# Layer 0: finer waits for the scores, a new order of rotations and masks on VectorE, and binary weights as plain signs

**Trace summary.** One profiled execution on the slowest core, in us unless ns is written; L12 is line 12 of the kernel. 1 busy time (PEld: TensorE's weight loads), 2 busy tenths in 40 slices (PEclk: granted clock), 3 DMA queues, 4 the chain that ended last, 5 costly groups with the idle time before them and its releaser, 6 DMA issues. The chain is left out here.

```text
span 1621.3 us, 39869 instructions
## 1 busy us (share of the span) xinstructions
PE 1464.4 (90%) x12452; PEld 1282.6 (79%) x12453; DVE 1008.3 (62%) x2288; ACT 635.3 (39%) x1413; POOL 469.7 (29%) x708
## 2 busy tenths in 40 slices
PE   0699999999999999999996999766699999999898
PEld 0588888888888888888885788644599999999787
DVE  5488787887878878788783489322244444444355
ACT  1244344443444434444342223211244444444365
POOL 2112121222212222122121067672133333333332
PEclk9999999999999999999998899899799999999999
DMA  8123332323323233232332433999611111111176
GB/s 258 41 71 78 89 91 73 88 75 88 92 73 88 75 88 91 74 88 75 88 91 80 142 113 118 314 361 303 182 49 47 48 47 46 49 46 49 36 240 177
DMA packets 180979, 175.13 MB, mean 108 GB/s; under 512 B 25687, under 2 KB 155482, under 8 KB 180698
## 3 DMA queue, kind: packets, MB, share of 16 engines
q1 hardware_dynamic: 156474, 142.80, 31.0%
q0 software_dynamic: 8448, 17.58, 3.0%
q10 hardware_dynamic: 16016, 14.23, 2.8%
HBM read 84.45 MB, written 48.12 MB: 82 GB/s over the span
## 5 line engine op out<-in xcount | busy, mean ns | idle before, releaser
L737 DVE TENSOR_TENSOR probs<-bank_s,decay 128x768 f32<-128x768 f32 x256 | 233.0, 951 | 7.2 <-PE bank_s L509 6.5
L509 PE MATMUL bank_s<-q_roped,k_roped 64*128 64x256 f32 (+1 forms) x2048 | 204.8, 340 | 14.5 <-DVE q_roped L751 14.5
L1359 POOL DMA_INDIRECT scratch_shares<-slot_result,slot_home x136 | 130.2, 957 | 297.4 <-DVE slot_home L1335 292.5
L509 PEld LDWEIGHTS bank_s<-q_roped,k_roped 64*128 64x128 f32 x2048 | 168.8, 189 | 46.3 <-issue 21.5
L521 PE MATMUL bank_av<-probs,v_rows 128*64 128x256 f32 (+1 forms) x2048 | 195.8, 334 | 0.2 <-ACT attn_outT L632 0.2
L632 ACT ACTIVATE attn_outT<-bank_av 128x512 f32<-128x512 f32 x128 | 76.7, 599 | 253.4 <-PE bank_av L521 253.4
L521 PEld LDWEIGHTS bank_av<-probs,v_rows 128*64 128x64 f32 x2048 | 127.6, 137 | 53.2 <-issue 1.4
L1338 DVE TENSOR_TENSOR slot_rowsT_low<-bank_rowsT,slot_rowsT_high 128x128 fp32r<-128x128 f32 x136 | 39.7, 292 | 208.8 <-ACT slot_rowsT_high L1314 208.8
L1310 ACT ACTIVATE silu_a<-bank_a 128x448 f32<-128x448 f32 x136 | 74.0, 544 | 220.9 <-PE bank_g L1267 220.9
L628 ACT ACTIVATE head_rows<-bank_q 128x512 f32<-128x512 f32 x160 | 95.7, 598 | 161.3 <-PE bank_q L488 139.1
L446 POOL TENSOR_SCALAR ln_var_eps<-ln_mean_var 128x2 f32<-128x2 f32 x64 | 14.3, 223 | 483.2 <-issue 269.2
(11 more groups left out here) (267 smaller groups left out, 3277.1 us busy)
## 6 DMA issues: line engine op xcount, KB each, us to landing
head_turned<-head_rows SPq DMA_DIRECT2D x640, 64.0 KB, 2.0
toeplitz<-scratch_kpad SPq DMA_DIRECT2D x24, 1024.0 KB, 10.8
scratch_slot_in<-zero_rows SPq DMA_DIRECT2D x34, 264.0 KB, 2.8
slot_rows<-scratch_slot_in SPq DMA_DIRECT2D x136, 66.0 KB, 1.8
taps_then_toeplitz<-scratch_kpad SPq DMA_DIRECT2D x8, 1024.0 KB, 11.2
expert_shares<-scratch_shares SPq DMA_DIRECT2D x32, 256.0 KB, 4.1
x<-in_x SPq DMA_DIRECT2D x8, 512.0 KB, 7.3
scratch_x2T<-x2T SPq DMA_DIRECT2D x32, 128.0 KB, 1.8
```

The costliest lines, as they stand in the source:

```text
L509: last = t.matmul(bank_s[j][:, h, c * S:c * S + S - c * P], kf[par][r, u // 2, c * P:(c + 1) * P], qs[u][r, j, c * P:S], start=True, stop= ...
L737: v.tensor_tensor(pp[u % 2][:, j], bank_s[j][:, :, 0:SCW], decay[:, 2 * u + j], ALU.mult).then_inc(mask_ready, 1)
L1359: g.indirect_dma_start(d["shares"], bass.IndirectOffsetOnAxis(ap=home[at][:, 0:1], axis=0), orow[ring][:], None).then_inc(stored[ring], 16)
```

**Starting point.**

| what | value |
|---|---|
| time, median of 3 | 1623.12 us |
| profiled execution: its time, its span | 1623.25 us, 1621.3 us |
| mean granted TensorE clock | 0.982 |
| PE busy, whole span | 1464.4 us (90%) |
| DVE busy, whole span | 1008.3 us (62%) |
| PE busy from 400 to 600 us (layer 0) | 197.14 of 200 us |
| DVE busy from 400 to 600 us | 158.82 of 200 us |
| ACT busy from 400 to 600 us | 88.32 of 200 us |
| start of the output sum (L783) in two sequences that follow each other | 402.76 us, 428.08 us |

**Computes.**

```python
xn = _layernorm(x)
x = x + _L0_attn_ref(xn, Wq, Wk, Wv, Wo) + _L0_ffn_ref(xn, w1, b1, w2, b2)
# attention: 16 heads of 64, 4 key/value heads; q and k rotated
x1, x2 = jnp.split(x, 2, axis=-1)
return x * cos + jnp.concatenate([-x2, x1], axis=-1) * sin
...
scores = jnp.einsum('bhtd,bhsd->bhts', qi, ki) * mask
o = jnp.einsum('bhts,bhsd->bhtd', scores, vi) + ...
# feed-forward
alpha = jnp.mean(jnp.abs(w), axis=1, keepdims=True)
bw = alpha * jnp.sign(w)
h = jax.nn.gelu(jnp.einsum('bsd,hd->bsh', x, bw1) + b1, approximate=False)
out = jnp.einsum('bsh,dh->bsd', h, bw2) + b2
```

**Patch.** Scores wait for the mask of each bank by itself instead of both masks of the quarter before. On DVE the join of the last query item stands ahead of the output sum instead of behind the third mask, and the join of the next sequence's first queries stands between the two halves of the last mask. The first feed-forward layer multiplies by bare signs in two matmuls per block; alpha is applied as the scale of the Gelu. The setup makes signs alone for the first matrix, and scales the second in one instruction instead of four.

```diff
@@ setup_block, DVE
                 step(v.tensor_scalar(ta[:], src, 0.0, None, ALU.is_gt))
                 step(v.tensor_scalar(tb[:], src, 0.0, None, ALU.is_lt))
-                step(v.tensor_tensor(ta[:], ta[:], tb[:], ALU.subtract))
-                for c in range(HB):
-                    a = alpha[:, c:c + 1] if m == 0 else alpha[:, HB:HB + 1]
-                    q = slice(c * P, (c + 1) * P)
-                    step(v.scalar_tensor_tensor(tb[:, q], ta[:, q], a, src[:, q], ALU.mult, ALU.subtract))
-                v.tensor_tensor(bw[:, m, :], tb[:], src, ALU.add).then_inc(s_bw, 1)
+                if m == 0:
+                    v.tensor_tensor(bw[:, m, :], ta[:], tb[:], ALU.subtract).then_inc(s_bw, 1)
+                else:
+                    step(v.tensor_tensor(ta[:], ta[:], tb[:], ALU.subtract))
+                    step(v.scalar_tensor_tensor(tb[:], ta[:], alpha[:, HB:HB + 1], src, ALU.mult, ALU.subtract))
+                    v.tensor_tensor(bw[:, m, :], tb[:], src, ALU.add).then_inc(s_bw, 1)
@@ layer0_block, PE
-                reach(pe, mask_ready, 2 * n)
                 for j in range(2):
+                    reach(pe, mask_ready, 2 * n - 1 + j)
...
-                    last = product(bank[:, c * S:(c + 1) * S], bw1h[:, rows], bw1l[:, rows], xnTh[par][:], xnTl[par][:])
+                    out = bank[:, c * S:(c + 1) * S]
+                    t.matmul(out, sign1T[:, rows], xnTh[par][:], start=True, stop=False)
+                    last = t.matmul(out, sign1T[:, rows], xnTl[par][:], start=False, stop=True)
@@ layer0_block, ACT
-                            last = a.activation(gh[:, k, :], (m1, m0)[half][:, c * S:(c + 1) * S], ACT.Gelu, bias=b1[:, k:k + 1])
+                            last = a.activation(gh[:, k, :], (m1, m0)[half][:, c * S:(c + 1) * S], ACT.Gelu, bias=b1[:, k:k + 1],
+                                                scale=alpha[:, k:k + 1])
@@ layer0_block, DVE
-            parts = ((wk, wkh, wkl), (wv, wvh, wvl), (wq, wqh, wql), (w["bw1T"], bw1h, bw1l))
+            parts = ((wk, wkh, wkl), (wv, wvh, wvl), (wq, wqh, wql))
...
-            def mask(b, u):
+            def mask(b, u, pairs=(0, 1)):
                 n = QUARTERS * b + u
-                for j in range(2):
+                for j in pairs:
...
                     cosine(q_item(b, 3), slot_of(par, 4), qs[3])
+                    join(q_item(b, 3), slot_of(par, 4), qs[3], landed(b, par, 4))
                 if prev:
...
                 if cur:
                     mask(b, 2)
-                    join(q_item(b, 3), slot_of(par, 4), qs[3], landed(b, par, 4))
...
                 if cur:
-                    mask(b, 3)
+                    mask(b, 3, pairs=(0,))
                 if nxt:
                     join(q_item(b + 1, 0), slot_of(nb, 1), qs[0], landed(b + 1, nb, 1))
+                if cur:
+                    mask(b, 3, pairs=(1,))
+                if nxt:
                     cosine(q_item(b + 1, 1), slot_of(nb, 2), qs[1])
```

More of the change, by code:

```diff
@@ L98, in layer0_loads @@
     wv = flat[0][:, at:at + NKV * HD]
-    at += NKV * HD
-    w["bw1T"] = flat[0][:, at:at + HID]
     w["wtap"] = flat[1][:, 0:TAPS * CH].rearrange("p (k h) -> p k h", k=TAPS)
@@ L140, in setup_block @@
         ta, tb = sb("sign_pos", [P, HID]), sb("sign_neg", [P, HID])
-        alpha = sb("alpha", [P, HB + 1])
+        alpha = w["alpha"]
         bw = sb("bw_rows", [P, 2, HID])
@@ L202, in _ @@
             act.wait_ge(s_turn, 1)
-            nc.scalar.activation(w["bw1T"], pt[0][:], ACT.Copy).then_inc(s_cp, 1)
+            nc.scalar.activation(w["sign1T"][:], pt[0][:], ACT.Copy).then_inc(s_cp, 1)
             act.wait_ge(s_turn, 2)
@@ L295, in layer0_block @@
         wq, wqh, wql, wk, wkh, wkl, wv, wvh, wvl, wo, rope_c, rope_s, decay, b1, b2, gate, rmsw, ident, flip, rownum = w["layer0"]
-        bw1h, bw1l = w["bw1h"], w["bw1l"]
+        sign1T, alpha = w["sign1T"], w["alpha"]
         loads, s_w, s_x = w["layer0_loads"], w["s_weights"], w["s_x"]
@@ L1539, in build_program @@
         with ExitStack() as first:
-            w["bw1h"] = first.enter_context(nc.sbuf_tensor("bw1T_high", [P, HID], F32R))
-            w["bw1l"] = first.enter_context(nc.sbuf_tensor("bw1T_low", [P, HID], F32R))
+            w["sign1T"] = first.enter_context(nc.sbuf_tensor("sign1T", [P, HID], F32R))
+            w["alpha"] = first.enter_context(nc.sbuf_tensor("alpha", [P, HB + 1], F32))
             w["bw2T"] = first.enter_context(nc.sbuf_tensor("bw2T", [P, HID], F32))
```

**Outcome.** The edit cost 1.7% of the run time.

The changed kernel takes 1651.99 us (median of 4 runs, 1648.12 to 1653.98) against 1624.17 us for the kernel before (median of 4, 1620.96 to 1625.47): ratio 1.0171, 95% interval 1.0147 to 1.0196. It is slower by 27.8 us. The profiled execution took 1648.12 us (span 1645.5 us, granted clock 0.982 as before).

What follows compares the result with a forecast made beforehand. VectorE's stretch, with TensorE's work outside it, was taken to set the period: 1.8 us lost, 0.9 returned, 0 to 0.3 more waiting, taken as +0.85 us for 31 sequences, 26 us, less perhaps 1 for setup: 1648 us, range 1630 to 1664.

Steps and rivals of the forecast that it cites:

- VectorE's stretch sets the period: Layer 0: VectorE's 11.04 us from output sum to next queries' rotation, with TensorE's work outside it, set the 25.4 us period.
- TensorE's saved work only becomes waiting: First feed-forward layer: a third fewer products, at most 1.1 us per sequence, beside VectorE's stretch, only makes TensorE wait longer.
- goes on 1.8 us later: Last queries' rotation, ahead of the output sum: VectorE stands for its transfers until about 404.6 instead of 402.76, 1.8 us lost.
- returns 0.9 us: Half mask moved behind the next queries' rotation: takes 0.91 us, half of 1.82, out of VectorE's stretch.
- the next queries' rotation is ready 0.9 us later: End of VectorE's stretch: 1.8 us lost, 0.9 us returned, rotation ready near 414.7 instead of 413.80.
- Another 0 to 0.3 us of TensorE waiting: Behind the next queries' rotation: second half mask and logits come later, another 0 to 0.3 us of TensorE waiting.
- The final addition of that rotation: Next queries' rotation on VectorE: its last addition, 1.04 us, may run shorter at another moment; no gain sized.
- The cheaper sign setup: Setup of the sign matrices: perhaps 1 us back, as other work ends after it.
- The other side: Transfers land by the output sum: nothing lost, 0.9 us per sequence gained, about 1596 us; faster was given 0.15.

**Why the prediction was right, and where it missed.**

The change made the kernel 27.8 us slower. The main cause is as forecast: the rotation of the last queries was put at a place in VectorE's program where its four transfers have not yet landed, so VectorE stands, and everything behind it with it. In the trace of the changed kernel it stood 3.13 us at that rotation in a sequence, 98.1 us between 60 and 860 us, where before it stood 1.40 us for the output sum, 44.2 us in all. Moving that rotation behind the output sum and the norm, and nothing else, cut that wait to 0.25 us and the time from 1652.0 to 1625.4 us. Landing the transfers about 1 us sooner, with the rotation left where the change put it, brought 1611.0 us (each item turned by two larger transfers in place of four, the swap of its halves left out). The Trainium skill, page "DMA: Bandwidth & Descriptors", section "Rules for kernel authors", says to issue a transfer early, compute, and wait on its semaphore late; the first of these two runs, with the wait moved later, agrees.

Point by point:

- **VectorE's stretch sets the period, so TensorE's saved work only becomes waiting.** Right for TensorE's saved work; but VectorE's work alone does not set the period, as the half mask shows below. With the signs alone the kernel took 1623.8 us (ratio 1.0, 0.999 to 1.001), and TensorE's wait for the rotated queries grew from 14.5 to 27.2 us.
- **VectorE, waiting for the last queries' transfers, goes on 1.8 us later.** Right: 1.73 us later, counted from the start of the key projection (2.13 us after it at 410.74, against 0.40 before). A copy was usable 3.85 us after its end, read as 4.0 us from the start of layer 0.
- **Half a mask moved behind the next queries' rotation returns 0.9 us.** This is the step that failed, though by luck it held in the sum. Alone, the half mask returned nothing: that kernel took 1634.3 us, 9.7 us more than before. The next queries' own transfers were the second path into the rotation, and in the kernel before they landed just as the full mask ended; with half of it gone VectorE stood 0.86 us for them. In the full change the 0.9 us did come back, because the early rotation of the last queries also released ScalarE's copy of the next queries: it then waited for TensorE (0.30 us) and no longer for that rotation (0.61 us before). From VectorE's first work to the end of the rotation it took 11.04 us before and 9.88 after: 0.91 us for the half mask, 0.21 us because the cosine step no longer waited for that copy, most of the difference of 1.16 us.
- **So the next queries' rotation is ready 0.9 us later.** Mis-sized: 1.73 - (11.04 - 9.88) = 0.57 us.
- **Another 0 to 0.3 us of TensorE waiting behind it, for the second half mask and the logits.** It measured 0.32 us, just past the end of that range: 0.12 us because the second scores wait for the second half mask (1.70 us for the 16 matmuls against 1.58), and some 0.2 us at the feed-forward's second layer, which waits for the logits (they start 1.06 us after their product, 0.84 before). That the two misses cancel is luck: 0.57 and 0.32 are 0.89 us, forecast was 0.85.
- **The final addition of that rotation, 1.04 us before, may run shorter.** It did not in the change (1.04 us); it did, 0.69 us, with the last queries' early rotation as the only edit.
- **The cheaper sign setup gives about 1 us back at the start.** Right: the first scores begin at 58.53 instead of 59.53 us.
- **The other side, about 1596 us if the transfers land by the output sum.** No run came to it: with the rotation put back behind the third mask, where VectorE does not wait for it, the kernel took 1634.1 us, and with it behind the norm 1625.4 us. The half mask's own price and the next queries' transfers stood in the way.

The early rotation cost 17.9 us inside the change (1652.0 us against 1634.1 with it put back) and 35.2 us as the only edit (1659.4 us). This shows that the parts have no price of their own here: each moves which of two paths, VectorE's program or a copy and its flight, ends last.

**What to carry to other kernels.**

A wait placed early in an in-order program costs by what could have been done meanwhile; before moving work up, add the time from its producer's end to landing (here 3.85 us, for four transfers issued one behind the other) and see whether the engine gets there later than that. Where two paths end together, as a mask and a flight did here, shortening one gives nothing, and what was moved out of it still has to be paid elsewhere. A price measured for one part of a change alone holds only in the state in which the other parts leave the paths: three edits that by themselves made 0, +10 and +35 us (the signs, the half mask, the early rotation) made +28 together.

**What the runs showed of the hardware.**

- The number of the transfers cost more than their size. Each of the four landed 2.0 us (median) after its issue, and the issue records on the queue are 0.59 us long (median): three of them and one flight are 3.77 us, of the 3.85 measured from copy to use. Two transfers with twice the rows had records of 0.49 us and landed after 2.3 us: 2.79 us, of 2.86 measured. So halving their number landed an item 1.0 us sooner, with the same bytes.
- An addition of 128x512 on VectorE with both inputs in SBUF took 0.69 us alone and 1.04 us where GpSimd's addition of 128x256 ran beside it; a mask, with one input in PSUM, kept its 1.81 us with that addition inside it. In the changed kernel VectorE's multiplication just before that addition, also with two inputs in SBUF, kept its 0.68 us beside the start of GpSimd's, which itself took 1.28 us there and 0.75 us beside the mask. The Trainium skill, page "SBUF — State Buffer", section "Who interferes with whom", says that a VectorE instruction with two SBUF inputs contends with a GpSimd instruction that reads SBUF, and that one with at most one SBUF input does not, outside the 2-port perf modes. The trace of the changed kernel and that of the kernel with the early rotation alone agree: 1.04 us against 0.69, and the mask unchanged.
- The Gelu of 128x256 with a scale for each row took 567 ns (median), with the plain scale 480 ns: 87 ns more. ScalarE had the room, as the kernel with the signs alone lost nothing. The Trainium skill, page "ScalarE: Activation LUTs", section "What ACT_TABLE_LOAD costs", puts about 93 ns on each operand that points to a column; the trace, with 87 ns, agrees.
